# Softmax denominators of an attention layer inverted head by head, and an output projection without the products that spread them

## The chip, the cores and the metric

The kernel runs on one core of one Trainium2 chip. The metric is the device time of one execution in microseconds (us). The kernel before was timed three times: 942.28, 944.56 and 945.47 us, median 944.56 us.

## What is computed

The whole program is a graph attention layer over 1250 nodes and 20000 edges, followed by a dense block on the same 1250 rows of 512 numbers: causal attention with 8 heads of 64, an output projection, a gate over 8 experts, and the experts. The change touches the dense attention's end and the output projection:

```
scores = q @ k.T (causal)                     # per head, 64 wide
attn   = softmax(scores, axis=-1)
o      = attn @ v                             # [heads, rows, 64]
y      = o.reshape(rows, 512) @ Wo
gate   = softmax(y @ gate_W + gate_b)
```

The softmax's division is done late: the kernel forms exp(score - maximum), multiplies that with v, and also adds it up over the keys. The sum is one number for each head and row ("weight sum"), and o has to be multiplied by its inverse before it goes through Wo.

## The kernel before, in words

Rows are padded to NP = 1280, 10 tiles of P = 128. Everything here is held transposed: features on partitions, rows along the free axis. `OT` is [128, 4, 1280]: head h sits in column block h // 2, in the lower 64 partitions if h is even and in the upper 64 if it is odd.

`attend` (line 1241) walks through 24 slots: 8 heads times 3 chunks of queries (4, 4 and 2 tiles). TensorE's program is written out by hand. In slot s it makes the transposed scores of the slot (`keys`), the row scores of slot s + 2 of which VectorE takes the maxima (`score`), and the value products of slot s - 1 (`values`). Chunks 0, 1 and 2 have 4, 8 and 10 key tiles. The value product has the head's v in 64 columns and ones in the other 64, so its PSUM result `psO` (two buffers, used in turn) holds o in one half of the partitions and the weight sum, repeated 64 times, in the other half. ScalarE does the exponentials (line 1422). Two slots later it copies o to `OT` (line 1408) and one partition of the sums to `sum_rows` (line 1409), and counts `o_read`. VectorE does the maxima two slots ahead (`maxima`, line 1460; its last step for a chunk is line 1464), the masked spread of the maxima (`max_row`, line 1446), and, at each head's chunk 0, the split of the next head's q (`stage`, line 1437). GpSimd zeroes the diagonal blocks (`cut`, line 1363) and splits q, k and v of the next head.

SyncE's queue stores each head's sums to DRAM (line 1325). After the last head it loads all of them back as [128, 2, 40] (line 1328), and the block ends. No engine goes from one block to the next before all of them have ended.

`combine_heads` (line 1580) then has this order. VectorE inverts the sums (line 1686, 128 x 80). SyncE stores them to DRAM (line 1634), waits, and loads them as 8 rows of 1280 (line 1636), a partition for each head. The columns are handled in NS = 5 steps of 256. For each step `part` has TensorE multiply a 0/1 matrix with those 8 rows (line 1721), which puts every head's inverse on its 64 partitions in PSUM. VectorE multiplies OT by it (line 1696), ScalarE makes the high part of the result (line 1664) and VectorE the low part (line 1698). `product` is the projection: for each of 4 blocks of outputs 3 groups of 4 matrix products (line 1734), hi*hi, lo*hi and hi*lo, after which ScalarE and VectorE take the block out of PSUM in two parts (lines 1669 and 1705). `gate` is the small product with the gate's weights (line 1744). `in_steps` sets the order on every engine: part 0, part 1, product 0, then a loop over n = 1 to 3 of part n + 1, product n, gate n - 1, then product 4, gate 3, gate 4. ScalarE makes the high part of Wo (line 1657), VectorE its low part (line 1688). SyncE asks for the first two experts' weights (line 1639) behind the inverse's transfers.

`run_experts` follows, in a block of its own.

## Time and profile before

| | |
|---|---|
| profiled execution, its own time | 942.49 us |
| its span, first to last instruction | 940.7 us |
| mean granted TensorE clock | 0.916 |
| busy: TensorE, its weight loads, VectorE, ScalarE, GpSimd | 803.5, 642.8, 494.4, 267.2, 357.0 us |
| attention's end, last value product | about 642 us from the start |
| output projection's first product | 660.66 us |
| first expert's first product | about 707.7 us |

The columns of the rows shown further on: in a timeline the start in us, the duration in us, the engine (PE is TensorE's products, PEld its weight loads, SPq an issue on SyncE's queue), the line, the operation, what it writes and reads, how often, and in brackets how long the engine had been idle before it and what released it. Times are counted from the start of the span.

### The profile page before, as it was taken

The page shows a single profiled execution, that of the slowest core. Times are in us where ns is not written, and L with a number is a line of the kernel's source. Part 1 is how long each engine was busy: PE and PEld are TensorE (multiplying, and loading weights), DVE is VectorE, ACT ScalarE, POOL GpSimd, SP SyncE. Part 2 cuts the span into 40 slices and gives each one's busy share as a digit, 9 for nine tenths or more (in the row PEclk, how much of TensorE's full clock was granted, in tenths as well). Part 3 has the DMA queues.
Part 4 walks back from the last instruction along what each step waited for, and adds up shares of the span by engine and source line. Part 5 has one row for each costly group of instructions (what it writes and reads, how often), then busy time and mean ns, then how long its engine had stood idle before and what let it go on. Part 6 is the DMA issues. An engine that isn't in the chain of part 4 may idle for free. (4 is left out here: it accounts for less than half of the span.)

```text
span 940.7 us, 12133 instructions
## 1 busy us (share of the span) xinstructions
PE 803.5 (85%) x4129; PEld 642.8 (68%) x4129; DVE 494.4 (53%) x935; ACT 267.2 (28%) x527; POOL 357.0 (38%) x367
## 2 busy tenths in 40 slices
PE   5860797897885689994999999995998999999998
PEld 3540686676764468783677777773886888888886
DVE  5780888778875556757555555522435332222333
ACT  3420000000002433333345454552334123332221
POOL 1005777777770121104345555510204044432332
PEclk9975789798988799996899999997899899999999
DMA  7416798988883100001000000003003011011002
GB/s 183 184 57 163 240 317 282 297 262 291 278 239 114 68 1 0 0 1 45 0 1 2 1 1 1 1 1 96 1 1 93 0 46 46 4 41 45 0 1 109
DMA packets 51043, 82.59 MB, mean 88 GB/s; under 512 B 21300, under 2 KB 25396, under 8 KB 50994
## 3 DMA queue, kind: packets, MB, share of 16 engines
q0 software_dynamic: 12512, 41.61, 14.4%
q1 hardware_dynamic: 33088, 36.33, 11.8%
q10 hardware_dynamic: 5394, 4.03, 1.5%
q8 instruction: 27, 0.44, 0.2%
q14 instruction: 22, 0.18, 0.1%
HBM read 70.07 MB, written 11.88 MB: 87 GB/s over the span
## 5 line engine op out<-in xcount | busy, mean ns | idle before, releaser
L1923 DVE SCALAR_TENSOR_TENSOR X<-psum,gates,X 128x512 f32<-128x512 f32 x80 | 60.0, 751 | 146.9 <-PE psum L1955 146.9
L942 PE MATMUL psum<-G,onehot 128*128 128x260 f32 x468 | 119.9, 422 | 9.3 <-DVE G L868 9.3
L155 POOL DMA_INDIRECT G<-source_table,sources x109 | 109.9, 1008 | 41.2 <-issue 39.6
L942 PEld LDWEIGHTS psum<-G,onehot 128*128 128x128 f32 x468 | 98.4, 212 | 28.2 <-DVE G L868 10.7
L1842 POOL TENSOR_TENSOR hid_lo<-hid,hid_hi 128x1024 fp32r<-128x1024 f32 (+1 forms) x24 | 48.4, 2030 | 136.1 <-ACT hid_hi L1875 136.1
L1529 PE MATMUL psum<-Qs,K_hi 128*128 128x256 f32 (+3 forms) x176 | 89.7, 513 | 3.0 <-ACT PT L1422 2.8
L1460 DVE TENSOR_REDUCE part_max<-psum 128x1 f32<-128x512 f32 (+1 forms) x112 | 60.8, 580 | 45.6 <-PE psum L1510 40.6
L1545 PE MATMUL psum<-w_stage,Vs 128*128 128x512 f32 (+1 forms) x192 | 74.7, 485 | 0.1
L1872 ACT ACTIVATE hid<-psum,b_col 128x512 f32<-128x512 f32 (+1 forms) x48 | 29.5, 615 | 149.2 <-PE psum L1942 135.9
L868 DVE TENSOR_TENSOR G<-G 128x512 f32<-128x512 f32 x109 | 68.1, 691 | 0.9 <-ACT G L910 0.9
L1422 ACT ACTIVATE w_stage<-psum 128x512 f32<-128x512 f32 (+1 forms) x96 | 43.7, 471 | 58.1 <-PE psum L1530 57.7
L1510 PE MATMUL psum<-K_hi,Qs 128*128 128x512 f32 (+2 forms) x144 | 49.8, 399 | 8.3 <-ACT K_hi L1414 4.9
L1530 PE MATMUL psum<-queries_maxima,K_lo 128*128 128x256 f32 (+3 forms) x176 | 55.8, 323 | 0.0
L932 PE MATMUL psum<-window_rows,onehot_T 128*128 128x16 bf16 (+1 forms) x471 | 13.9, 170 | 45.6 <-DVE onehot_T L835 45.6
L1529 PEld LDWEIGHTS psum<-Qs,K_hi 128*128 128x128 f32 x176 | 34.3, 195 | 22.6 <-ACT w_stage L1422 7.3
L1363 POOL TENSOR_SCALAR_AFFINE_SELECT PT<-PT 128x128 f32<-128x128 f32 x48 | 13.7, 292 | 93.5 <-ACT PT L1422 92.3
L932 PEld LDWEIGHTS psum<-window_rows,onehot_T 128*128 128x128 bf16 (+1 forms) x471 | 13.1, 97 | 49.5 <-issue 31.7
L1545 PE MATMUL psum<-PT,Vs 128*128 128x256 f32 (+3 forms) x160 | 45.1, 397 | 0.0
L1530 PEld LDWEIGHTS psum<-queries_maxima,K_lo 128*128 128x128 f32 x176 | 34.4, 196 | 15.6 <-issue 11.8
L155 POOL DMA_INDIRECT s_then_sums_then_results<-source_table,sources x40 | 40.4, 1009 | 12.2 <-issue 12.2
L910 ACT ACTIVATE G<-shifted 128x56 f32<-128x56 f32 (+4 forms) x19 | 4.6, 244 | 141.9 <-DVE shifted L861 141.9
L1422 ACT ACTIVATE PT<-psum 128x256 f32<-128x256 f32 (+1 forms) x80 | 30.7, 394 | 47.1 <-PE psum L1530 47.1
(267 smaller groups left out, 1722.9 us busy)
## 6 DMA issues: line engine op xcount, KB each, us to landing
w_stage<-in_L_ffn_W_dram SPq DMA_DIRECT2D x16, 512.0 KB, 4.6
targets_row<-target_table SPq DMA_DIRECT2D x12, 416.0 KB, 10.5
held<-sums SPq DMA_DIRECT2D x13, 260.0 KB
sums<-flush SPq DMA_DIRECT2D x13, 260.0 KB, 3.9
source_table<-row SPq DMA_DIRECT2D x10, 260.0 KB, 2.1
sums<-zeros ACTq DMA_DIRECT2D x1, 2600.0 KB, 9.7
out_dram<-X SPq DMA_DIRECT2D x4, 512.0 KB
G<-source_table,sources POOLq DMA_INDIRECT x109, 4.3
```

The costliest lines, as they stand in the source:

```text
L155: nc.gpsimd.indirect_dma_start(G[0:ne, t, :], None, source_table, bass.IndirectOffsetOnAxis(ap=sources[0:ne, n:n + 1], axis=0)).then_inc(g ...
L868: nc.vector.tensor_tensor(by_head(G[u % SETS]), by_head(rows_of(u, k)), G[u % SETS][0:ne, t, D:ROW].rearrange("p (h o) -> p h o", o=1).bro ...
L942: last = nc.tensor.matmul(psN[b][i], onehot[o][0:ne, t, :], G[b][0:ne, t, i * HALF:(i + 1) * HALF], start=(t == 0), stop=(t == nt - 1))
L1422: nc.scalar.activation(PT[s % 2][kt][:, lo:hi], psK[n % 2][:, lo:hi], ACT.Exp).then_inc(weighed, 1)
L1460: nc.vector.tensor_reduce(to, region[s % REGIONS][:, 0:k1 - k0], X_AXIS, ALU.max, negate=True).then_inc(maxed, 1)
L1510: last = nc.tensor.matmul(region[s % REGIONS][:, a - k0:e - k0], Q[b][:, i * P:(i + 1) * P], K_hi[b][:, a:e], start=True, stop=not diagonal)
L1529: nc.tensor.matmul(out[:, lo:hi], K_hi[b][:, kt * P:(kt + 1) * P], Q[b][:, columns], start=True, stop=False)
L1530: nc.tensor.matmul(out[:, lo:hi], K_lo[b][:, kt * P:(kt + 1) * P], QM[b][:, columns], start=False, stop=True).then_inc(keyed, 1)
L1545: last = nc.tensor.matmul(psO[s % 2][:, lo:hi], Vs[h % 2][:, kt, :], PT[s % 2][kt][:, lo:hi], start=(kt == 0), stop=(kt == KEYS[c] - 1))
L1842: nc.gpsimd.tensor_tensor(hid_lo[:, :, n0:n1], hid[s][:, :, 0:n1 - n0], hid_hi[:, :, n0:n1].bitcast(F32), ALU.subtract).then_inc(hid_lo_re ...
L1872: nc.scalar.activation(hid[s][:, f, 0:n1 - n0], psH[(FC * s + f) % NB][:, 0:n1 - n0], ACT.Gelu_apprx_tanh, bias=b1_col[:, bass.ds(FC * e + ...
L1923: nc.vector.scalar_tensor_tensor(X[:, t, :], psE[t % NO][:, :], gates[:, t, bass.ds(e, 1)], X[:, t, :], ALU.mult, ALU.add).then_inc(mixed, 1)
```

## The change

1. In `attend`, SyncE's queue now handles a head at a time for heads 0 to 6: it stores the sums, loads them as 128 x 10, waits until VectorE has inverted them, stores them and loads them spread over the head's 64 partitions (64 x 1280, into space of QT that is free by then).
2. VectorE inverts the sums of head h - 2 at the end of its turn for (h, chunk 0), and multiplies OT of head h - 2 by the inverse (64 x 1280, `divide`) at the end of its turn for (h, chunk 2). After its loop it divides head 5, takes chunk 0 of head 7, inverts and divides head 6, and takes chunks 1 and 2 of head 7.
3. Head 7 goes another way: `last_results` inverts the 64 repeated sums in PSUM itself (64 x 512 or 64 x 256) and multiplies with the values in PSUM. ScalarE no longer copies head 7.
4. In `combine_heads` the inversion, both transfers, the 0/1 matrix, TensorE's spread products and VectorE's multiplication are gone. TensorE waits for high and low parts only where it uses them first. The high and low parts of the gate's weights are made after product 0, and TensorE waits for the low one there.

```diff
-SPREAD = KC * NP // P
+SPREAD = NP // P
@@ attend, SyncE
-                for h in range(H):
-                    j, b = h // 2, h % 2
-                    row = (1 - b) * DH
+                for h in range(H - 1):
+                    b = h % 2
+                    rows, others = halves(h)
                     sp.wait_ge(o_read, NC * (h + 1))
-                    sp.dma_start(sums_row[b:b + 1, j * NP:(j + 1) * NP], sum_rows[row:row + 1, :]).then_inc(sums_stored[b], 16)
-                for b in range(2):
-                    sp.wait_ge(sums_stored[b], 16 * (H // 2))
-                sp.dma_start(weight_sums[:, :, :], sums_row.rearrange("b (p k) -> p b k", k=SPREAD)).then_inc(sums_compact, 16)
-                sp.wait_ge(sums_compact, 16)
+                    sp.dma_start(sums_row[h:h + 1, :], sum_rows[others.start:others.start + 1, :]).then_inc(sums_stored[b], 16)
+                    sp.wait_ge(sums_stored[b], 16 * (h // 2 + 1))
+                    sp.dma_start(weight_sums[:, b, :], sums_row[h].rearrange("(p k) -> p k", k=SPREAD)).then_inc(sums_compact, 16)
+                    sp.wait_ge(inverted, h + 1)
+                    sp.dma_start(inverse_row[h].rearrange("(p k) -> p k", k=SPREAD), weight_sums[:, b, :]).then_inc(inverse_stored, 16)
+                    sp.wait_ge(inverse_stored, 16 * (h + 1))
+                    sp.dma_start(inverse[rows, :], inverse_row[h].partition_broadcast(DH)).then_inc(inverse_spread, 16)
@@ attend, ScalarE
-                        if s >= 2 and kt == RESULT_STEP[c]:
+                        if s >= 2 and kt == RESULT_STEP[c] and SLOTS[s - 2][0] < H - 1:
                             results(*SLOTS[s - 2])
-                for s in (len(SLOTS) - 2, len(SLOTS) - 1):
-                    results(*SLOTS[s])
@@ attend, VectorE
+                def invert_sums(h):
+                    dve.wait_ge(sums_compact, 16 * (h + 1))
+                    nc.vector.reciprocal(weight_sums[:, h % 2, :], weight_sums[:, h % 2, :]).then_inc(inverted, 1)
+                def divide(h):
+                    rows, _ = halves(h)
+                    dve.wait_ge(inverse_spread, 16 * (h + 1))
+                    nc.vector.tensor_tensor(OT[rows, h // 2, :], OT[rows, h // 2, :], inverse[rows, :], ALU.mult).then_inc(divided, 1)
+                def last_results(c):
+                    h, n = H - 1, len(CHUNKS[c]) * P
+                    rows, others = halves(h)
+                    q0, ps = CHUNKS[c][0] * P, psO[chunk_no(h, c) % 2]
+                    dve.wait_ge(attended, chunk_no(h, c) + 1)
+                    if c > 0:
+                        dve.wait_ge(o_read, chunk_no(h, c))
+                    nc.vector.reciprocal(last_inverse[rows, 0:n], ps[others, 0:n]).then_inc(last_inverted, 1)
+                    dve.wait_ge(last_inverted, c + 1)
+                    nc.vector.tensor_tensor(OT[rows, h // 2, q0:q0 + n], ps[rows, 0:n], last_inverse[rows, 0:n], ALU.mult).then_inc(o_read, 1)
@@ end of VectorE's loop over the slots
+                    if c == 0 and h >= 2:
+                        invert_sums(h - 2)
+                    if c == 2 and h >= 2:
+                        divide(h - 2)
+                divide(H - 3)
+                last_results(0)
+                invert_sums(H - 2)
+                divide(H - 2)
+                last_results(1)
+                last_results(2)
@@ combine_heads, SyncE
-                sp.wait_ge(inverse_ready, 1)
-                sp.dma_start(inverse_row.rearrange("b (p k) -> p b k", k=SPREAD), weight_sums[:, :, :]).then_inc(inverse_stored, 16)
-                sp.wait_ge(inverse_stored, 16)
-                sp.dma_start(inverse_rows[:, :], inverse_row.rearrange("b (j n) -> (b j) n", n=NP)).then_inc(rows_ready, 16)
@@ combine_heads, ScalarE (part, and behind product 0)
-                    act.wait_ge(divided, n + 1)
+                    act.wait_ge(gate_loaded, 32)
+                    nc.scalar.activation(gW_hi[:, :, :], gW[:, :, :], ACT.Copy).then_inc(gate_hi_ready, 1)
@@ combine_heads, VectorE
-                nc.vector.reciprocal(weight_sums[:, :, :], weight_sums[:, :, :]).then_inc(inverse_ready, 1)
-                    dve.wait_ge(spread, n + 1)
-                    nc.vector.tensor_tensor(OT[:, :, cols], psI, OT[:, :, cols], ALU.mult).then_inc(divided, 1)
-                in_steps(dve, part, product, lambda n: None)
+                in_steps(dve, part, product, lambda n: None, low_weights)
@@ combine_heads, TensorE
-                def part(n):
-                    if not (isinstance(n, int) and n == 0):
-                        pe.wait_ge(divided, n)
-                    for c in range(KC):
-                        last = nc.tensor.matmul(psI[:, c, :], select[:, c, :], inverse_rows[:, bass.ds(n * STEP, STEP)],
-                                                start=True, stop=True)
-                    last.then_inc(spread, 1)
                 def product(n):
                     if isinstance(n, int) and n == 0:
-                        pe.wait_ge(wo_lo_ready, 1)
-                    pe.wait_ge(ot_lo_ready, n + 1)
+                        pe.wait_ge(wo_hi_ready, 1)
+                    pe.wait_ge(ot_hi_ready, n + 1)
...
+                            if m == 0 and i == 1 and isinstance(n, int) and n == 0:
+                                pe.wait_ge(wo_lo_ready, 1)
+                            if m == 0 and i == 2:
+                                pe.wait_ge(ot_lo_ready, n + 1)
...
-                pe.wait_ge(gate_lo_ready, 1)
-                pe.wait_ge(select_ready, 2)
-                pe.wait_ge(rows_ready, 16)
-                in_steps(pe, part, product, gate)
+                in_steps(pe, lambda n: None, product, gate, lambda: pe.wait_ge(gate_lo_ready, 1))
```

## Rows read from the trace of the kernel before

**Rows 1.** Stretches: length, each engine's busy us (instructions), TensorE clock, DMA share, GB/s.

```profile
385.00:640.00 255.00, 237.92 (x1135) 176.06 (x1134) 136.02 (x246) 116.10 (x258) 94.54 (x134) 0.95 0.02 5
650.00:662.00 12.00, 8.79 (x22) 6.31 (x23) 4.50 (x5) 1.06 (x1) 0.00 (x0) 0.50 0.52 178
```

**Rows 2.** Timeline from the attention's end to the projection's start: start, us, engine, line.

```profile
642.92 0.21 SPq L1325 DMA_DIRECT2D sums_row<-s_then_sums_then_results  x1
644.20 0.39 SPq L1328 DMA_DIRECT2D weight_sums<-sums_row  x1
...
646.49 1.91 ACT L1657 ACTIVATE Wo_hi<-weights_ahead 128x2048 fp32r<-128x2048 f32 x1 [3.59 <-PEq L1317]
...
647.37 0.37 SPq L1634 DMA_DIRECT2D inverse_row<-weight_sums  x1
...
648.43 2.29 DVE L1688 TENSOR_TENSOR Wo_lo<-weights_ahead,Wo_hi 128x2048 fp32r<-128x2048 f32 x1 [1.27 <-ACT Wo_hi L1657]
649.69 0.30 SPq L1636 DMA_DIRECT2D inverse_rows<-inverse_row  x1
...
651.90 3.75 PE L1721 MATMUL psum<-inverse_rows,select_head 8*128 8x256 f32 x8 [9.80 <-DMA inverse_rows<-inverse_row]
...
656.94 1.06 ACT L1664 ACTIVATE OT_hi<-s_then_sums_then_results 128x1024 fp32r<-128x1024 f32 x1 [8.31 <-DVE s_then_sums_then_results L1696]
...
658.02 1.22 DVE L1698 TENSOR_TENSOR OT_lo<-s_then_sums_then_results,OT_hi 128x1024 fp32r<-128x1024 f32 x1 [1.12 <-ACT OT_hi L1664]
...
660.66 1.22 PE L1734 MATMUL psum<-OT_hi,Wo_hi 128*128 128x256 f32 x4
...
661.68 1.05 PE L1734 MATMUL psum<-OT_hi,Wo_lo 128*128 128x256 f32 x4
...
662.54 1.05 PE L1734 MATMUL psum<-OT_lo,Wo_hi 128*128 128x256 f32 x4
```

**Rows 3.** The same timeline, the projection's first steps.

```profile
668.98 1.99 PE L1721 MATMUL psum<-inverse_rows,select_head 8*128 x8
...
669.51 0.42 DVE L1705 TENSOR_TENSOR yT_lo<-psum,yT_hi 128x256 fp32r<-128x256 f32 x1 [1.01 <-ACT yT_hi L1669]
...
670.90 0.74 PE L1734 MATMUL psum<-OT_hi,Wo_hi 128*128 x4
...
678.24 1.99 PE L1721 MATMUL psum<-inverse_rows,select_head 8*128 x8
...
680.15 0.74 PE L1734 MATMUL psum<-OT_hi,Wo_hi 128*128 x4
```

**Rows 4.** A stretch of 2 us behind the projection's start.

```profile
666.00:668.00 2.00, 2.00 (x18) 2.00 (x18) 0.43 (x1) 0.73 (x2) 0.00 (x0) 0.98 0.00 0
```

**Rows 5.** VectorE's groups by line and shape: busy us, mean ns, idle before.

```profile
L1437 DVE TENSOR_TENSOR Qs<-QT,Qs 64x1280 fp32r<-64x1280 f32 x8 | 11.9, 1486 | 1.8 <-ACT Qs L1412 1.6
...
L1686 DVE RECIPROCAL weight_sums<-weight_sums 128x80 f32<-128x80 f32 x1 | 0.7, 653 | 19.4 <-PEq L1317 19.4
...
L1093 DVE RECIPROCAL s_then_sums_then_results<-s_then_sums_then_results 128x48 f32<-128x48 f32 x1 | 0.5, 453 | 0.0
```

**Rows 6.** Timeline of VectorE in the attention's last two heads.

```profile
614.28 0.16 DVE L1464 TENSOR_REDUCE neg_max<-part_max 128x4 f32<-128x8 f32 x1
616.88 1.29 DVE L1460 TENSOR_REDUCE part_max<-psum 128x1 f32<-128x512 f32 x2 [2.43 <-PE psum L1510]
...
626.73 0.41 DVE L1446 TENSOR_TENSOR queries_maxima<-psum,blocks 4x256 fp32r<-4x256 f32 x1 [5.55 <-PE psum L1519]
```

**Rows 7.** Timeline of SyncE's queue in the attention: heads 0 to 6, merged.

```profile
479.20 146.47 SPq L1325 DMA_DIRECT2D sums_row<-s_then_sums_then_results  x7
```

**Rows 8.** DMA issues: count, KB each, median us from issue to landing.

```profile
targets_row<-target_table SPq DMA_DIRECT2D x12, 416.0 KB, 10.5
...
s_then_sums_then_results<-sums SPq DMA_DIRECT2D x2, 260.0 KB, 2.9
```

**Rows 9.** Timeline of GpSimd beside VectorE's line 1437 (474.95 to 476.43).

```profile
475.76 0.83 POOL L1363 TENSOR_SCALAR_AFFINE_SELECT w_stage<-w_stage 128x128 f32<-128x128 f32 x1 [0.81 <-ACT w_stage L1422]
```

More of the change, by code:

```diff
@@ L121, in build @@
                           [room[:, NT * ROW + i * D:NT * ROW + (i + 1) * D] for i in range(3)])
-            attend(nc, sem, psum, ident, QT, KT, V, OT, sum_rows, stage[1:3], weight_sums, sums_row, weights_ahead, wo_loaded, Wo, masks)
+            attend(nc, sem, psum, ident, QT, KT, V, OT, sum_rows, stage[1:3], sums_row, inverse_row, weights_ahead, wo_loaded, Wo, masks)
         F = W1.shape[2]
@@ L132, in build @@
         weights_hi, weights_lo = sem("expert_weights_hi"), sem("expert_weights_lo")
-        combine_heads(nc, sem, carrier, psum, bank, OT, weight_sums, inverse_row, yT, logits, raw, parts, weights_loaded, weights_hi, weights_lo,
+        combine_heads(nc, sem, carrier, psum, bank, OT, yT, logits, raw, parts, weights_loaded, weights_hi, weights_lo,
                       weights_ahead, wo_loaded, gate_W, gate_b, W1, W2)
@@ L1238, in _, with attend @@
                 transpose_heads(NT - 1, 1)
-def attend(nc, sem, psum, ident, QT, KT, V, OT, sum_rows, stage, weight_sums, sums_row, Wo_raw, wo_loaded, Wo, masks):
+def attend(nc, sem, psum, ident, QT, KT, V, OT, sum_rows, stage, sums_row, inverse_row, Wo_raw, wo_loaded, Wo, masks):
     ctx = ExitStack()
@@ L1272, in attend @@
         MOST = -(-NT * P // REGION)
+        weight_sums = sb("weight_sums", [P, 2, SPREAD])
+        last_inverse = QT[:, 1, :]
+        inverse = QT[:, 0, :]
         part = [sb(f"part_max{b}", [P, CQ, MOST]) for b in range(2)]
@@ L1284, in attend @@
         sums_stored = [sem(f"sums_stored{b}") for b in range(2)]
-        sums_compact = sem("sums_compact")
+        sums_compact, inverted, inverse_stored, inverse_spread, last_inverted, divided = (
+            sem("sums_compact"), sem("sums_inverted_of_head"), sem("inverse_stored"), sem("inverse_spread"), sem("last_inverted"), sem("divided"))
         region = [psum[:, n * REGION:(n + 1) * REGION] for n in range(REGIONS)]
@@ L1577, in _, with combine_heads @@
                     values(len(SLOTS) - 1, n)
-def combine_heads(nc, sem, carrier, psum, bank, OT, weight_sums, inverse_row, yT, logits, raw, parts, weights_loaded, weights_hi, weights_lo,
+def combine_heads(nc, sem, carrier, psum, bank, OT, yT, logits, raw, parts, weights_loaded, weights_hi, weights_lo,
                   Wo_raw, wo_loaded, gate_W, gate_b, W1, W2):
@@ L1601, in combine_heads @@
         gate_hi_ready, gate_lo_ready = sem("gate_hi_ready"), sem("gate_lo_ready")
-        inverse_ready, rows_ready = sem("inverse_ready"), sem("inverse_rows_ready")
-        selecting, select_ready = sem("selecting"), sem("select_ready")
-        inverse_stored = sem("inverse_stored")
-        spread, divided = sem("inverse_spread"), sem("o_divided")
         ot_hi_ready, ot_lo_ready = sem("ot_hi_ready"), sem("ot_lo_ready")
@@ L1642, in _ @@
             def _(pool):
-                step = Chain(pool, selecting)
-                step(nc.gpsimd.memset(select[:, :, :], 0.0))
-                for b in range(2):
-                    half = select[:, :, b * DH:(b + 1) * DH]
-                    nc.gpsimd.affine_select(out=half, in_=half, compare_op=ALU.not_equal, fill=1.0, base=-b * KC,
-                                            pattern=[[-1, KC], [0, DH]], channel_multiplier=1).then_inc(select_ready, 1)
                 for w in range(2):
@@ L1706, in product, with low_weights @@
                                                 ALU.subtract).then_inc(y_lo_ready, 1)
-                in_steps(dve, part, product, lambda n: None)
+                def low_weights():
+                    dve.wait_ge(gate_hi_ready, 1)
+                    nc.vector.tensor_tensor(gW_lo[:, :, :], gW[:, :, :], gW_hi[:, :, :].bitcast(F32), ALU.subtract).then_inc(gate_lo_ready, 1)
+                dve.wait_ge(wo_hi_ready, 1)
+                nc.vector.tensor_tensor(Wo_lo[:, :, :], Wo_raw[:, :, :], Wo_hi[:, :, :].bitcast(F32),
+                                        ALU.subtract).then_inc(wo_lo_ready, 1)
+                in_steps(dve, part, product, lambda n: None, low_weights)
             @block.tensor
```

15 lines of the change are left out of this document (2 added, 13 removed).

## Prediction, made before the result was known

> **What bounds the kernel now.** I read the busy time by stretch first. From 385 to 640 us TensorE works 237.92 of 255 us at a granted clock of 0.95 [rows 1]: the attention is TensorE's, and nothing that other engines gain there is time gained. Between attention and projection TensorE has no such hold: in 650 to 662 it is busy 8.79 of 12 us, but at clock 0.50, the lower of its two levels, 1.2 GHz [rows 1], and with products that only spread numbers. So I took the timeline of the hand-over. The last sums leave at 642.92, the load behind them is issued at 644.20, all engines start the next block near 646.5, the inverse goes out at 647.37 and comes back from 649.69, TensorE had been idle 9.80 us when its first spread product starts at 651.90, and the first useful product starts at 660.66 [rows 2]. Those 14.2 us from 646.5 to 660.66 are one serial chain. The second place is each later step: the spread products run from 668.98 and the useful ones go on at 670.90; again 678.24 and 680.15 [rows 3].
>
> **The change, part by part.** I count from T, the moment at which the engines enter the projection's block: 646.5 before.
>
> *Start of product 0.* Before it came 14.2 us after T. Now it needs Wo's high part and OT's high part, both on ScalarE: 1.91 + 1.06 [rows 2], with 0.1 for hand-overs 3.1 us. Gain 11.1.
>
> *Stalls in product 0.* TensorE now starts ahead of the low parts. At the low clock a group of four products takes 0.86 (661.68 to 662.54 [rows 2]). The first ends at T + 4.0. Wo's low part starts when ScalarE has finished, at T + 1.95, and takes 2.29: with the hand-over T + 4.3, a stall of 0.35. The second group ends at T + 5.15; OT's low part, 1.22 behind Wo's on VectorE, is there at T + 5.55, a stall of 0.4. Together 0.75 lost.
>
> *Product 0 itself.* Before, from 660.66 to 668.98, it took 8.3 us [rows 2, 3], partly at the low clock: in 666 to 668 the clock is at 0.98, the upper level, 2.4 GHz [rows 4]. TensorE had done spread products from 651.90 on without the clock rising. Whether products that start 8.8 us sooner after a shorter idle time see an earlier or a later rise, no row shows. Bounds: 8.3 as before, and 12 groups at 0.86, 10.3, if the clock stays low throughout. I take the middle, 9.3: 1.0 lost, 0 to 2.
>
> *The gate's weights.* TensorE now waits for their low part behind product 0. VectorE's last subtraction of product 0 ended at 669.93, 0.95 after TensorE was through [rows 3]; the small copy runs on ScalarE beside it, and a small subtraction with its hand-over adds 0.25. So TensorE idles 1.2 us (0.95 to 1.6), where before spread products took 1.92 [rows 3]. Gain 0.7. Queued behind this wait on TensorE is product 1, so the 1.2 us count in full.
>
> *The other two spread products.* The loop ran them three times; the first is settled above. 678.24 to 680.15 is 1.9 us of TensorE's own time [rows 3], and TensorE is the bound of this stretch: in each step of 9.25 us (670.90 to 680.15 [rows 3]) ScalarE and VectorE have one 1.06 and one 1.22 piece and four small ones each. Gain 2 x 1.9 = 3.8. With VectorE's 128 x 1024 multiplication gone nothing new is late. The experts' weights are asked for sooner after T than before, so the first one's arrival stays hidden behind product 0.
>
> Sum with T unchanged: -11.1 + 0.75 + 1.0 - 0.7 - 3.8 = -13.85.
>
> *Where T goes.* Now VectorE's tail decides it, no longer SyncE's load. Its prices: a reciprocal of 128 x 48 took 453 ns and of 128 x 80 653 ns [rows 5], so 6.25 ns an element on a base of 153 ns. That gives 0.22 for 128 x 10, 3.35 for 64 x 512 and 1.75 for 64 x 256. These two come out of PSUM and reach six times beyond the rows, so the price is an extrapolation; 3.2 to 3.6 for the larger. A multiplication of 64 x 1280 costs 1.49, as line 1437 does [rows 5]; of 64 x 512 by share 0.65, of 64 x 256 0.35. The store of the inverse and the wait for it take 2.3 (647.37 to 649.69 [rows 2]). The spreading load moves 64 rows of 5 KB, 320 KB; it isn't in the trace. Bounds of issue to landing: below, 1.8 if it took no longer than what lay between a load's issue and the block's end (644.20 to about 646 [rows 2]); above, 10.5, as for the 416 KB spread load of the edge stage [rows 8], which ran beside heavy traffic. The nearest row in size on a quieter queue is 260 KB in 2.9 [rows 8], and the attention moves 5 GB/s [rows 1]: I take 3.0.
>
> Step by step: VectorE's turn for head 7, chunk 0 ends at 621.2 (626.73 less 5.55 idle [rows 6]), and it inverts head 5 there. SyncE's store and wait: issue of the spreading load at 623.8, landed 626.8. `max_row` runs at 626.73 to 627.14 [rows 6], so dividing head 5 starts at 627.2 and ends at 628.7. Chunk 0 of head 7: 3.35 + 0.65 + 0.2 for waits, 632.9. Head 6's sums left by 625.67 (479.20 + 146.47 [rows 7]) and are long loaded; inverted 633.1. Store, wait 635.5; spread 638.6; divided 640.1. Chunk 1: 644.3. Chunk 2 (its values are ready before 642.92 [rows 2]): 646.6. Block change 0.45: T = 647.1, against 646.5. Loss 0.6. With a landing of 1.8 it is -0.6; above 3.3 every us of landing counts twice, once for head 5 and once for head 6: a landing of 5.5 gives about +5.
>
> *VectorE's and SyncE's work inside the attention.* Six divisions of 1.49 and six inversions of 0.22 on VectorE. The division comes behind line 1464, which ends at 614.44, in front of the 2.43 us in which VectorE waits for TensorE until 616.88 [rows 6]; it fits with 0.9 to spare. The inversion falls ahead of the longer gap. Queued behind each are the maxima of the slot after next, and TensorE waits for those; but the wait for the spread load ends some 10 us before it is asked for (for head 4: inverted about 598.4, which is 24.4 before 621.2 + 1.5; landed 603.8, needed 614.4). SyncE's queue issues five transfers a head in 24.4 us (146.47 / 6 [rows 7]) with waits of 2 us between; the next head's store is late by at most 5 us and its slot has no reader before the next turn. ScalarE's removed copies of head 7 weren't on the path. I take 0 (-0.3 to +6, a us each head, if the cover fails).
>
> Against this change a contention counts. GpSimd's diagonal cut costs 0.29 alone; beside VectorE's 64 x 1280 subtraction it took 0.83 and ended just behind it [rows 9]. The division is such an instruction. The Trainium skill ("SBUF — State Buffer", on port contention) says that a two-input VectorE operation out of SBUF and a GpSimd operation that reads SBUF exclude each other for a whole instruction; by that rule, the trace agrees. The price: a division from 614.5 to 616.0 holds the cut due about 615.8 for 0.2 us, and its reader on TensorE comes over 1 us later. It changes no term.
>
> Total: -13.85 + 0.6 = -13.25. The profiled execution took 942.49 us (span 940.7), which gives 929.2; it lies 2.1 below the median of the three runs, 944.56, so on the median's footing 931.3. That is my number.
>
> **The rivals.**
> A. The spreading load is slow, 5 to 8 us, with TensorE's projection as forecast: T moves by 4 to 10 us, time 935 to 941. For it: the edge stage's 10.5 us. Against: that ran with the DMA engines most of the time full.
> B. Slower than before. The same load lands as the edge stage's did. VectorE stands in its queue before the division of head 5 and again before head 6, with chunks 0 to 2 of head 7 behind it. The gain of 13.25 is used up at a landing of 3.3 + 13.25 / 2 = 9.9 us; at 10.5 T is 1.2 later than break-even, 946, and more if head 7's value products then wait for their PSUM buffer.
> C. VectorE's extra work in the attention isn't covered: 1 us a head, six heads, 937; to cancel the whole gain it would take 2.2 a head, more than the instructions' own 1.7. For it: the cover has only 0.9 spare. Against: VectorE waits for TensorE, not the reverse, at both places that rows 6 show.
> D. The clock stays low through product 0, or another low stretch appears among the experts because all stages begin at another moment: 1 to 4 us, 932 to 935; it can also vanish, 928.
> E. The serial chain wasn't the bound (TensorE then waits for Wo or the experts' weights as long): no change, 944.5. Wo was loaded long before, and its high part took only 1.91 [rows 2], so I hold it nearly excluded.
> F. The reciprocals of head 7 cost more than rows 5 let expect, as they read PSUM and are six times longer. At eight passes of line 1437's 1.16 ns an element (1486 / 1280 [rows 5]), 9.3 ns, the 1280 elements of the three together take 11.9 in place of 8.4 us: T 3.5 later, 935. Against: 6.25 ns an element between 48 and 80 [rows 5]. The Trainium skill ("VectorE: DVE Perf Modes", where it explains the eight slices) gives the reciprocal a repeat count of 8; rows 5 come out at 5.4 of line 1437's elements.
>
> **How the numbers follow.** Forecast with D's variations 0.73, A 0.10, C 0.06, B 0.04, E 0.03, F 0.04. Range: below, a landing of 1.8 (-1.2), the upper clock (-1), a vanished low stretch or the spread of the runs (-2): 927. Above, it takes in half of A and C: 937. About 0.15 is left out. A difference of 0.3% (2.8 us) is what a measurement can tell from none: faster 0.92 (forecast, A, C and F without their worst), same 0.04, slower 0.04.
>
> **What would show it.** The first line-1734-like product about 3 us after the block change and no 8-row products; TensorE idle about 1.2 us before product 1; steps of about 7.2 us in place of 9.25; VectorE's reciprocals of 64 x 512 at 3.35 us; the block change near 647; each head still 24.4 us. Wrong it would be if the spreading load landed later than 5 us, if the per-head period grew, or if product 0 started later than T + 4.

## Result and the profile after

The changed kernel took 927.22 us (median of 6 runs, 923.98 to 928.57) against 942.76 us for the kernel before, which had been run three times more by then. The ratio, taken over the single runs, is 0.9825, 95% interval 0.9802 to 0.9848; the quotient of the two medians is 0.9835. Two later sets, of five runs each, with their own runs of before beside them, gave 0.9821 (0.9799 to 0.9844) and 0.9824 (0.9795 to 0.9853). A sixth run of the second of them, at 954.11 us and a granted clock of 0.837 where the others have 0.917 to 0.924, is left out as slow. So the change makes the kernel about 1.75% faster, 15.5 to 17 us. The number on record, 931.3, was 4.1 too high. The measured time lies at the lower end of its range, 927: the median is 0.2 above it, and by the ratio, 0.9825 of 942.76, the time is 926.3, just under it.

The page of the changed kernel, its first part:

```profile
span 923.2 us, 12062 instructions
...
PE 787.6 (85%) x4089; PEld 631.5 (68%) x4089; DVE 509.0 (55%) x949; ACT 263.7 (29%) x521; POOL 357.2 (39%) x364
```

TensorE has 40 instructions and 16 us of busy time less. VectorE has 15 us more: the change moves work onto an engine that had room for it. This profiled execution took 924.97 us, 2.25 below its own median, so its span of 923.2 shows the gain against 940.7 somewhat larger (17.5) than the medians do (15.5).

The hand-over, in the timeline of the changed kernel (lines have moved: 1494 and 1496 are `last_results`, 1485 `divide`, 1480 `invert_sums`, 1673 Wo's high part, 1676 and 1703 OT's parts, 1741 the projection, 1715 the gate's low part). It answers to [rows 2]:

```profile
626.16 0.41 DVE L1449 TENSOR_TENSOR queries_maxima<-psum,blocks 4x256 fp32r<-4x256 f32 x1 [5.42 <-PE psum L1552]
626.61 1.49 DVE L1485 TENSOR_TENSOR s_then_sums_then_results<-s_then_sums_then_results,QT 64x1280 f32<-64x1280 f32 x1
628.01 3.35 DVE L1494 RECIPROCAL QT<-psum 64x512 f32<-64x512 f32 x1
631.40 0.69 DVE L1496 TENSOR_TENSOR s_then_sums_then_results<-psum,QT 64x512 f32<-64x512 f32 x1
632.12 0.22 DVE L1480 RECIPROCAL weight_sums<-weight_sums 128x10 f32<-128x10 f32 x1
...
632.37 0.32 SPq L1332 DMA_DIRECT2D inverse_row<-weight_sums  x1
633.77 0.45 SPq L1334 DMA_DIRECT2D QT<-inverse_row  x1
...
637.38 1.48 DVE L1485 TENSOR_TENSOR s_then_sums_then_results<-s_then_sums_then_results,QT 64x1280 f32<-64x1280 f32 x1 [5.04 <-DMA QT<-inverse_row]
638.90 3.35 DVE L1494 RECIPROCAL QT<-psum 64x512 f32<-64x512 f32 x1
642.28 0.69 DVE L1496 TENSOR_TENSOR s_then_sums_then_results<-psum,QT 64x512 f32<-64x512 f32 x1
643.08 1.75 DVE L1494 RECIPROCAL QT<-psum 64x256 f32<-64x256 f32 x1
644.87 0.43 DVE L1496 TENSOR_TENSOR s_then_sums_then_results<-psum,QT 64x256 f32<-64x256 f32 x1
...
645.60 1.91 ACT L1673 ACTIVATE Wo_hi<-weights_ahead 128x2048 fp32r<-128x2048 f32 x1 [8.49 <-PEq L1320]
...
648.55 1.19 PE L1741 MATMUL psum<-OT_hi,Wo_hi 128*128 128x256 f32 x4 [7.02 <-ACT OT_hi L1676]
649.88 1.23 PE L1741 MATMUL psum<-OT_hi,Wo_lo 128*128 128x256 f32 x4
651.02 1.22 PE L1741 MATMUL psum<-OT_lo,Wo_hi 128*128 128x256 f32 x4
652.04 1.06 PE L1741 MATMUL psum<-OT_hi,Wo_hi 128*128 128x256 f32 x4
```

VectorE waits 5.04 us for the spreading load of head 6 (the bracket at 637.38) and then works through to 645.30; the block changes at 645.60. The first useful product comes 2.95 us later, where before it came 14.2 us after the change. What the steps became, in the same timeline, against [rows 3]:

```profile
656.76 0.64 PE L1741 MATMUL psum<-OT_lo,Wo_hi 128*128 128x256 f32 x4
658.84 0.76 PE L1741 MATMUL psum<-OT_hi,Wo_hi 128*128 x4 [1.44 <-DVE gate_lo L1715]
...
666.08 0.64 PE L1741 MATMUL psum<-OT_hi,Wo_hi 128*128 x4
...
673.22 0.64 PE L1741 MATMUL psum<-OT_hi,Wo_hi 128*128 x4
```

The bracket in the second row is the new wait: TensorE idles 1.44 us for the gate's low part. After it the steps take 7.24 and 7.14 us, where they took 9.25.

**Where the time went, by stage.** Four moments cut each trace: the start of the last value products (V, the row of 12 at the attention's end), the block change (T, start of Wo's high part), the start of product 1, and the first expert's first product.

| kernel | first sums to V | V to T | T to product 1 | product 1 to experts | experts to the end |
|---|---|---|---|---|---|
| before | 160.35 | 6.94 | 24.41 | 36.82 | 232.98 |
| changed | 160.11 | 6.61 | 13.24 | 32.62 | 231.74 |
| changed, 2nd trace | 160.12 | 6.71 | 13.78 | 32.62 | 232.16 |
| changed, 3rd trace | 160.11 | 6.63 | 13.82 | 32.61 | 232.23 |

The first column starts at SyncE's first store of sums (479.20 in the kernel before) and holds 7 of the 8 heads. In the changed kernel it repeats to 0.01 us, while the start of that store itself moves by 2 us from one trace to the next (478.88 and 480.50 in two traces of the same changed kernel). Nothing the change touches lies ahead of it. From V to the experts the gain is 68.17 - 52.47 = 15.7 us, and 15.1 in each of the other two traces; the attention gives 0.24, the experts about 1.

### The profile page after: what moved, and what is told of

Same layout as the page of the kernel before. It is cut to its first block and busy times, and to the rows that moved or that the text cites. A ratio compares the mean times of both kernels' runs of the same rounds, so it can differ in the third digit from the quotient of the medians.

```text
span 923.2 us, 12062 instructions
## 1 busy us (share of the span) xinstructions
PE 787.6 (85%) x4089; PEld 631.5 (68%) x4089; DVE 509.0 (55%) x949; ACT 263.7 (29%) x521; POOL 357.2 (39%) x364
## 5 line engine op out<-in xcount | busy, mean ns | idle before, releaser
L941 PE MATMUL psum<-G,onehot 128*128 128x260 f32 x468 | 116.3, 412 | 9.7 <-DVE G L867 9.7
L941 PEld LDWEIGHTS psum<-G,onehot 128*128 128x128 f32 x468 | 95.2, 206 | 28.2 <-DVE G L867 12.1
L1368 POOL TENSOR_SCALAR_AFFINE_SELECT PT<-PT 128x128 f32<-128x128 f32 x48 | 14.2, 306 | 91.5 <-ACT PT L1427 90.3
L941 PE MATMUL psum<-s_then_sums_then_results,onehot 128*128 128x260 f32 (+1 forms) x160 | 42.1, 428 | 4.7 <-DVE s_then_sums_then_results L867 4.7
```

Of the source, the lines that this page charges most:

```text
L941: last = nc.tensor.matmul(psN[b][i], onehot[o][0:ne, t, :], G[b][0:ne, t, i * HALF:(i + 1) * HALF], start=(t == 0), stop=(t == nt - 1))
```

## Experiments

Each kernel is the changed one with the edit shown. Times are medians, beside the control of the same set: 925.65 us (ratio 0.9821) for the first, 927.63 (0.9824) for the set of "eight more multiplications", "three" and "four edits". The set of "gate's weights earlier", "order of VectorE's tail" and "TensorE kept busy", and that of "one more multiplication", ran without the control and are read by their traces and ratios.

**The control.** 

> The changed kernel itself, as the control for what follows. Both theories: 0.980 to 0.985 of the kernel before, that is 924 to 929 us against about 943.

 It came out at 925.65 us, and for the later set: 

> The changed kernel once more, as the control on this chip. Both theories: 924 to 928 us.

 That gave 927.63. Both as expected; their stages are in the table above.

**Head 7 through DRAM.**

```diff
-                for h in range(H - 1):
+                for h in range(H):
-                        if s >= 2 and kt == RESULT_STEP[c] and SLOTS[s - 2][0] < H - 1:
+                        if s >= 2 and kt == RESULT_STEP[c]:
                             results(*SLOTS[s - 2])
+                for s in (len(SLOTS) - 2, len(SLOTS) - 1):
+                    results(*SLOTS[s])
...
-                last_results(0)
                 invert_sums(H - 2)
                 divide(H - 2)
-                last_results(1)
-                last_results(2)
+                invert_sums(H - 1)
+                divide(H - 1)
```

> Undoes one part: head 7 goes through DRAM like the other heads, no reciprocals out of PSUM. Theory (taking head 7 off the transfer chain is a large part of the gain): its sums are copied by about 641.8, then store 1.3, load 1.7, inversion 0.3, store 1.4, spreading load 3.6, division 1.5, block change 0.3: projection's block from about 652 instead of 645.6, the run 6 to 7 us slower than the changed kernel. Rival (VectorE's long reciprocals, 8.4 us, cost as much as the transfers would): within 2 us of the changed kernel.

Measured: 934.09 us, ratio 0.9916 (0.9896 to 0.9936), 8.4 slower than the control; V to T is 13.45 us in place of 6.71, 6.7 more, which is the theory's 6 to 7. The rest of the 8.4 is the movement of the start (480.04 against 478.91) and the spread of the runs. VectorE and SyncE's queue in this kernel's timeline show why:

```profile
643.52 0.24 SPq L1328 DMA_DIRECT2D sums_row<-s_then_sums_then_results  x1
644.77 0.33 SPq L1330 DMA_DIRECT2D weight_sums<-sums_row  x1
646.60 0.32 SPq L1332 DMA_DIRECT2D inverse_row<-weight_sums  x1
648.15 0.45 SPq L1334 DMA_DIRECT2D QT<-inverse_row  x1
...
651.80 1.49 DVE L1487 TENSOR_TENSOR s_then_sums_then_results<-s_then_sums_then_results,QT 64x1280 f32<-64x1280 f32 x1 [5.24 <-DMA QT<-inverse_row]
```

Four transfers and a division lie bare, 9.8 us from 643.52 to 653.29. The reciprocals out of PSUM are expensive (8.45 us for head 7), but most of them run beside TensorE's work or the transfers of head 6: in the changed kernel VectorE ends 3.8 us behind TensorE's last value product (641.53 to 645.30), here 10.6 us (642.69 to 653.29). The rival falls. ScalarE copies head 7 again in this kernel, and from the first sums to V it takes 160.11 us, as in the changed one.

**Spread products put back into the loop steps.**

```diff
+                def part(n):
+                    if isinstance(n, int):
+                        return
+                    for c in range(KC):
+                        nc.tensor.matmul(psI[:, c, :], select[:, c, :], inverse_rows[:, bass.ds(n * STEP, STEP)],
+                                         start=True, stop=True)
...
-                in_steps(pe, lambda n: None, product, gate, lambda: pe.wait_ge(gate_lo_ready, 1))
+                in_steps(pe, part, product, gate, lambda: pe.wait_ge(gate_lo_ready, 1))
```

(`n` is a plain number only outside the loop, so `part` adds its products in the three loop steps alone. In this kernel GpSimd also fills both inputs with zeros at the start of the block, and TensorE waits for that first.)

> Puts the four 8-row products back into each of the three loop steps of the projection, on zeros, with nobody reading them. Theory (TensorE bounds these steps): 1.9 us a step, 5.7 us slower than the changed kernel, steps of 9.1 instead of 7.14 us. Rival (what the removed steps cost was VectorE's multiplication and its handshakes, not TensorE's time): under 2 us slower.

Measured: 932.99 us, ratio 0.9908 (0.9883 to 0.9933), 7.3 slower. From T to the experts it takes 53.83 us against 46.40 in the control: 7.4. Steps are 9.24 us apart (670.23 to 679.47 between two spreads), as the theory said, and the rival falls. The three groups of spread products account for about 5.9 of it (1.8, 2.0 and 2.1). The rest is the clock. The stretches of this kernel, columns as in [rows 1]:

```profile
659.00:661.00 2.00, 1.49 (x7) 1.31 (x8) 0.25 (x2) 2.00 (x3) 1.16 (x1) 1.00 0.00 0
661.00:663.00 2.00, 2.00 (x14) 1.67 (x13) 1.16 (x1) 0.64 (x1) 2.00 (x2) 0.88 0.03 8
663.00:665.00 2.00, 2.00 (x11) 2.00 (x10) 0.72 (x2) 0.38 (x1) 2.00 (x1) 0.50 0.00 0
665.00:667.00 2.00, 2.00 (x15) 2.00 (x15) 0.27 (x1) 0.38 (x1) 0.53 (x1) 0.77 0.02 4
```

The granted clock is at the lower level for 0.48 of the 2 us from 661 (0.88), for all of the next two and for 0.92 of the 2 us after that (0.77), 3.4 us in all. What TensorE did before it fell was to idle 1.24 us for the gate's low part, then 1.9 us of 8-row products, then 1.1 us of full-height ones. No such fall is in the projection of the three traces of the changed kernel, which idles 1.4 us there and has no 8-row products, nor in that of the kernel before, which has the 8-row products without the idle time. The groups in this stretch are 0.85 us apart where they are 0.48 elsewhere, and the step with the fall is 1.5 us longer than the next (10.72 against 9.24): 5.9 and 1.5 make the 7.4.

**Every spreading load twice.**

```diff
-                    sp.dma_start(inverse[rows, :], inverse_row[h].partition_broadcast(DH)).then_inc(inverse_spread, 16)
+                    sp.dma_start(inverse[rows, :], inverse_row[h].partition_broadcast(DH)).then_inc(spread_once, 16)
+                    sp.wait_ge(spread_once, 16 * (h + 1))
+                    sp.dma_start(inverse[rows, :], inverse_row[h].partition_broadcast(DH)).then_inc(inverse_spread, 16)
```

> Every head's spreading load is done twice, one behind the other, so it lands about 3.6 us later. Theory (in the tail a later landing counts for head 5 and for head 6; head 5 has 0.8 us of slack): 2.8 + 3.6 = 6.4 us slower than the changed kernel, heads in the attention as long as before. Rival 1 (only head 6 counts): 3.6. Rival 2 (the attention's heads are held up as well): over 10 us.

Measured: 932.15 us, ratio 0.9899 (0.9874 to 0.9924), 6.5 slower; V to T 14.14 us, 7.4 more; first sums to V 160.12, unchanged. The delay counts once for head 5 and once for head 6, and not at all inside the attention. Both rivals fall. VectorE in this kernel's timeline:

```profile
629.51 1.49 DVE L1488 TENSOR_TENSOR s_then_sums_then_results<-s_then_sums_then_results,QT 64x1280 f32<-64x1280 f32 x1 [3.40 <-DMA QT<-inverse_row]
...
635.02 0.22 DVE L1483 RECIPROCAL weight_sums<-weight_sums 128x10 f32<-128x10 f32 x1
644.46 1.48 DVE L1488 TENSOR_TENSOR s_then_sums_then_results<-s_then_sums_then_results,QT 64x1280 f32<-64x1280 f32 x1 [9.21 <-DMA QT<-inverse_row]
```

VectorE waits for the load (the bracket) 3.40 us ahead of head 5's division and 9.21 ahead of head 6's; in the changed kernel it waits not at all and 5.04. The 7.4 are 1.0 more than the theory's 6.4, as one more load with its wait cost 4.2 us at head 6 (9.21 less 5.04) and not 3.6, and at head 5 the same less its slack of 0.8.

**Eight more multiplications ahead of each division.**

```diff
...
+                        for _ in range(2):
+                            for a in range(0, NP, 320):
+                                e = min(a + 320, NP)
+                                extra_step(nc.vector.tensor_tensor(scratch[rows, 0:e - a], OT[rows, (h - 2) // 2, a:e], inverse[rows, a:e], ALU.mult))
                         divide(h - 2)
```

> Before each of the five divisions inside the attention VectorE does eight more multiplications of 64 x 320 into a scratch tile, each waiting for the one before, together about 4 us a head, where the changed kernel leaves it 1.0 us idle. Theory (the cover is just that idle time): VectorE's maxima come 3 us late in each of five heads and TensorE waits for most of it, 8 to 15 us slower than the changed kernel. Rival (TensorE has more slack than VectorE's idle time says, since scores are made ahead): under 2 us slower.

Measured: 964.38 us, ratio 1.0224 (1.0199 to 1.0248), 36.8 slower than the control, far past the theory's 8 to 15. The direction is the theory's; the size isn't. The timelines of VectorE and GpSimd in this kernel:

```profile
519.96 6.96 DVE L1526 TENSOR_TENSOR scratch<-s_then_sums_then_results,QT 64x320 f32<-64x320 f32 x8
...
522.59 1.42 DVE L1526 TENSOR_TENSOR scratch<-s_then_sums_then_results,QT 64x320 f32<-64x320 f32 x1
...
522.25 1.41 POOL L1378 CAST Qs<-QT 64x1280 fp32r<-64x1280 f32 x1
523.61 1.51 POOL L1379 CAST K_hi<-KT 64x1280 fp32r<-64x1280 f32 x1
525.18 1.39 POOL L1380 CAST K_hi<-KT 64x1280 fp32r<-64x1280 f32 x1
...
529.08 0.80 PE L1552 MATMUL psum<-K_hi,Qs 128*128 128x512 f32 x1 [5.84 <-DVE part_max L1465]
```

The eight take 6.96 us, not 4. A median one lasts 0.49 us, but from 522.25 on GpSimd prepares the next head, and there a multiplication of VectorE lasts 1.42, three of the eight: the two engines take turns, each copy of GpSimd (1.25 us where it runs alone) and each multiplication of VectorE waiting for the other. VectorE is then 5.9 us late, and TensorE waits 5.84 for a maximum. The clock does the rest. Stretches of this kernel and, last, of the changed one, columns as in [rows 1]:

```profile
524.00:526.00 2.00, 0.00 (x0) 0.00 (x0) 1.93 (x3) 0.59 (x2) 1.94 (x2) 0.93 0.00 0
526.00:528.00 2.00, 0.00 (x0) 0.00 (x0) 1.97 (x2) 0.00 (x0) 1.93 (x3) 0.50 0.00 0
...
532.00:534.00 2.00, 2.00 (x12) 1.65 (x11) 0.93 (x2) 0.38 (x1) 0.29 (x1) 0.86 0.00 0
481.00:681.00 200.00, 170.33 (x780) 123.83 (x779) 122.20 (x200) 80.50 (x188) 75.78 (x99) 0.91 0.05 13
479.00:639.00 160.00, 157.34 (x776) 114.71 (x775) 91.69 (x161) 79.13 (x184) 66.71 (x98) 1.00 0.06 16
```

While TensorE waits, the granted clock falls to the lower level at 525.7 (0.93 in its stretch) and is back at 532.6 (0.86); the 3.5 us of work from 529.08 on at half speed cost about 1.7. SyncE's stores of the inverse are 31.9 us apart there (504.18 and 536.08) instead of 24.35: 7.55 more, the 5.84 and the 1.7. So past the cover a us cost more than a us here, for two reasons: part of the added work runs into GpSimd's, and TensorE's wait is followed by a stretch at the lower clock.

**One more multiplication ahead of each division.**

```diff
...
+                        for _ in range(1):
+                            for a in range(0, 320, 320):
+                                e = min(a + 320, NP)
+                                extra_step(nc.vector.tensor_tensor(scratch[rows, 0:e - a], OT[rows, (h - 2) // 2, a:e], inverse[rows, a:e], ALU.mult))
```

> As the kernel with eight more multiplications a head, but with one of them (0.87 us with its wait, against 1.03 us that VectorE has idle there). Theory (the idle time is the cover, up to its end and not past it): no cost; from the first head's sums on SyncE's queue to the last value products 160.1 us, as in every run of the changed kernel. Rival (each us on VectorE is passed on to TensorE, since eight more cost more than their excess over the idle time): 0.9 us in each of five heads, 164.5 us.

Measured: 926.40 us, ratio 0.9825 (0.9797 to 0.9853), and 160.12 us from the first sums to V. No cost. The instruction took 0.49 us, less than the 0.87 expected, and half of the idle time is left in this kernel's timeline:

```profile
613.55 0.47 DVE L1526 TENSOR_TENSOR scratch<-s_then_sums_then_results,QT 64x320 f32<-64x320 f32 x1
614.06 1.49 DVE L1487 TENSOR_TENSOR s_then_sums_then_results<-s_then_sums_then_results,QT 64x1280 f32<-64x1280 f32 x1
616.06 1.29 DVE L1465 TENSOR_REDUCE part_max<-psum 128x1 f32<-128x512 f32 x2 [0.51 <-PE psum L1552]
```

The rival falls. The two runs together say that VectorE's idle time at this place is a cover: inside it work is free, far beyond it TensorE stands. Where exactly it ends, no run shows, as none lies between half of the idle time and 5.9 us past it.

**Gate's weights earlier.**

```diff
             part(1)
+            early()
             product(0)
...
-                def first_weights():
+                def gate_high():
                     act.wait_ge(gate_loaded, 32)
                     nc.scalar.activation(gW_hi[:, :, :], gW[:, :, :], ACT.Copy).then_inc(gate_hi_ready, 1)
...
-                in_steps(dve, part, product, lambda n: None, low_weights)
+                in_steps(dve, part, product, lambda n: None, early=low_weights)
```

> The high and low parts of the gate's weights are made behind the first two parts of OT instead of behind product 0. Theory (TensorE's 1.44 us of idle time ahead of product 1 is this wait): 1.4 us faster than the changed kernel. Rival (TensorE would then wait at the same place for ScalarE, which is busy with the first expert's weights): no difference.

Measured: 927.05 us, ratio 0.9838 (0.9819 to 0.9856), no gain against the controls' 0.982. In the trace the stage does gain: T to product 1 is 12.06 us against 13.24 to 13.82, and TensorE goes on without a gap:

```profile
659.16 0.64 PE L1744 MATMUL psum<-OT_lo,Wo_hi 128*128 128x256 f32 x4
659.64 0.64 PE L1744 MATMUL psum<-OT_hi,Wo_hi 128*128 x4
```

So the rival falls too: TensorE doesn't wait for anything else there. The 1.4 us are below what five runs resolve (the interval is 3.5 us wide); in this trace the experts' stage took 232.86 us, the longest of any changed kernel, which hides it, and V to T is 7.08 us in place of 6.61 to 6.71.

**Order of VectorE's tail.**

```diff
+                invert_sums(H - 2)
                 last_results(0)
-                invert_sums(H - 2)
                 divide(H - 2)
```

> VectorE inverts head 6 before it takes chunk 0 of head 7, so that the transfers run beside the 3.35 us reciprocal. Theory (the order of VectorE's tail costs it 5.0 us of waiting): division of head 6 starts near 634 instead of 637.4, then the tail is bound by TensorE's last value product (641.5) plus 2.2 us, the block changes 1.5 us sooner, 1.5 us faster. Rival (the sums of head 6 aren't there yet, the wait moves ahead of chunk 0): no gain.

Measured: 923.77 us, ratio 0.9793 (0.9772 to 0.9814); V to T 5.09 us, 1.5 to 1.6 less than in the changed kernel, as expected. Now TensorE releases the last two chunks, and not the transfer. VectorE in this kernel's timeline:

```profile
635.58 1.48 DVE L1485 TENSOR_TENSOR s_then_sums_then_results<-s_then_sums_then_results,QT 64x1280 f32<-64x1280 f32 x1 [1.29 <-DMA QT<-inverse_row]
638.94 3.35 DVE L1494 RECIPROCAL QT<-psum 64x512 f32<-64x512 f32 x1 [1.88 <-PE psum L1578]
...
643.41 1.75 DVE L1494 RECIPROCAL QT<-psum 64x256 f32<-64x256 f32 x1 [0.39 <-PE psum L1578]
```

**TensorE kept busy at the hand-over.**

```diff
+                pe.wait_ge(maxed, NPC * H)
+                for _ in range(4):
+                    nc.tensor.matmul(region[0], ident[:, :], X[:, 0, :], start=True, stop=True)
@@ start of the projection's block
+                for _ in range(3):
+                    nc.tensor.matmul(bank[0], ident[:, :], X[:, 0, :], start=True, stop=True)
```

> Adds TensorE work that nobody reads where it is idle: four 128x512 products of the identity with X behind the last value product, three at the start of the projection's block. Theory (the low clock at product 0 comes from TensorE's idle time at the hand-over): clock at the upper level through product 0, which then takes about 5.8 us plus 1.5 of stalls instead of 8.7, 1.4 us faster. Rival (the clock falls anyhow, and the added products at the low clock hold up product 0): 0 to 3 us slower.

Measured: 925.75 us, ratio 0.9827 (0.9807 to 0.9848): no difference in the medians. In the traces the clock does what the theory says. The stretches of this kernel, columns as in [rows 1]:

```profile
640.00:652.00 12.00, 10.31 (x37) 5.89 (x35) 9.55 (x7) 3.81 (x3) 0.00 (x0) 1.00 0.26 73
```

and of the changed kernel:

```profile
640.00:652.00 12.00, 4.84 (x21) 4.03 (x20) 9.59 (x7) 3.81 (x3) 0.00 (x0) 0.66 0.37 112
652.00:660.00 8.00, 6.56 (x47) 6.36 (x46) 1.89 (x6) 3.72 (x8) 1.04 (x1) 0.87 0.26 97
```

The clock stays at 1.00 instead of falling, and T to product 1 is 11.89 us against 13.24 to 13.82. The gain is 1.4 to 1.9 and no more, since at full speed TensorE waits longer for the low parts of Wo and OT: block 0 takes 3.05 us with two waits of 0.62 and 0.40, where without waits three groups take 1.44.

**Three and four edits together.** The three are gate early, tail order and warm. The fourth splits Wo's first quarter ahead of the rest:

```diff
-                nc.scalar.activation(Wo_hi[:, :, :], Wo_raw[:, :, :], ACT.Copy).then_inc(wo_hi_ready, 1)
+                nc.scalar.activation(Wo_hi[:, :, 0:P], Wo_raw[:, :, 0:P], ACT.Copy).then_inc(wo_hi_ready, 1)
...
+                    if isinstance(n, int) and n == 0:
+                        nc.scalar.activation(Wo_hi[:, :, P:D], Wo_raw[:, :, P:D], ACT.Copy).then_inc(wo_hi_ready, 1)
```

(the same on VectorE for the low part, with one wait more on TensorE, and three and one unread products in place of four and three)

> Three edits at once: gate weights' parts ahead of product 0, head 6 inverted ahead of chunk 0 of head 7, and unread TensorE products at the hand-over. Each took 1.4 to 1.6 us from its own stage in the traces. Theory (they act on three different stages and add): 4.5 us off the way from the last value product to the first expert's product, 3 to 5 us faster than the changed kernel. Rival (the low clock only moves to the experts' stage and gives it back): under 2 us faster.

Three edits: 922.43 us, ratio 0.9775 (0.9752 to 0.9799), 5.2 under the control. V to the experts: 49.09 us against 53.06, 4.0 less where 4.5 was expected. V to T gained only 0.4 of the 1.5: TensorE's four unread products ran to 646.97 and were now the last thing in the block.

> As the kernel with three edits, and besides the first quarter of Wo is split into its parts ahead of the rest, so that product 0 can start about 1.3 us sooner and stalls less; fewer unread products (three and one). Theory: another 2 us off, 5 to 7 us faster than the changed kernel. Rival (with TensorE started sooner it waits for Wo's low part in block 1 instead): no gain over the three edits.

Four edits: 920.16 us, ratio 0.9756 (0.9734 to 0.9778), 7.5 under the control, 46.64 us from V to the experts, 6.4 less. This is the fastest version, 2.4% under the kernel before. ScalarE and TensorE in its timeline:

```profile
646.51 0.63 ACT L1677 ACTIVATE Wo_hi<-weights_ahead 128x512 fp32r<-128x512 f32 x1 [7.28 <-PEq L1320]
...
648.19 0.72 PE L1757 MATMUL psum<-OT_hi,Wo_hi 128*128 128x256 f32 x4 [0.26 <-issue]
...
651.32 0.73 PE L1757 MATMUL psum<-OT_hi,Wo_lo 128*128 128x256 f32 x4 [0.71 <-DVE Wo_lo L1715]
```

Product 0 starts 1.7 us behind the block change. The rival has a part of the truth, TensorE waits 0.71 us for Wo's low part in block 1, but the gain is larger.

## Why the prediction was right in kind and too high in number

The mechanism held: the serial chain and the spread products were the time that could be taken. Two terms of the sum were mis-sized and the footing was too high, all to the same side. Product 0 was put at 9.3 us and took 7.9 to 8.5. T was put 0.6 us later and came 0.2 to 0.3 sooner, mainly as the store of the inverse was priced at 2.3 by a row of eight times its size and took 1.4. By its own steps:

- **The serial chain is what goes.** Held. T to product 1 fell from 24.41 to 13.2 to 13.8 us. The forecast for it was 14.35 (3.1 + 0.75 + 9.3 + 1.2).
- **Start of product 0, 3.1 us after T.** 2.95.
- **Stalls, 0.75.** Block 0 took 3.49 us (648.55 to 652.04) against 2.73 in the kernel before, also at the low clock (660.66 to 663.39): 0.76.
- **Product 0 itself, 9.3 as the middle of 8.3 and 10.3.** This step failed. Without its stalls it took 7.9 in the profiled trace (648.55 to 657.24, less 0.76) and 8.5 in the two controls. The clock rose near 654.0, 655.5 and 657.0 in the three, 5.5 to 6.8 us after product 0 had started, and in the kernel before near 666.1, 5.4 us after it had started [rows 4]; the 8.8 us ahead of it, 8-row products with 1.32 us of idling between, had brought no earlier rise. The value was near the lower bound. Mis-sized by 0.8 to 1.4; the middle was taken for want of a row, and where in the bounds the time fell was not foreseen.
- **The gate's wait, 1.2.** 1.6 from the end of product 0 (657.24) to 658.84. Mis-sized by 0.4 the other way. The stage's experiment shows that the wait isn't needed.
- **The other spread products, 3.8.** 4.2 (36.82 to 32.6).
- **T, 0.6 later.** This step failed too. It came 0.3 sooner, counted from V (0.2 and 0.3 in the controls): mis-sized by 0.8 to 0.9. Of VectorE's tail nearly every price held: reciprocals of 3.35 and 1.75 us as extrapolated from [rows 5], multiplications of 0.69 and 0.43 for 0.65 and 0.35, and the spreading load landed in 3.6 for 3.0. What failed is the store of the inverse: 2.3 was taken from the store of 128 x 80, while the one of 128 x 10 needed 1.4 (632.37 to 633.77). The slower landing took 0.6 of that back; a block change of 0.3 for 0.45 and hand-overs a few tenths shorter make up the rest. The division of head 5 began right behind `max_row`, as forecast.
- **The attention's extra work, 0.** Held to 0.01 us: 160.11 or 160.12 in every changed kernel with at most one more multiplication. The 0.24 less than before was not forecast. ScalarE's copies of head 7 are not the cause, as the kernel that has them again also takes 160.11; the cause stays open.
- **The contention that spoke against the change.** No term moved, as said. The Trainium skill ("SBUF — State Buffer", on port contention) states that VectorE's two-input instruction out of SBUF and GpSimd's instruction that reads SBUF exclude each other for a whole instruction; by that rule, the trace agrees, and the run with eight more multiplications shows the price when it isn't hidden, 1.42 us for an instruction of 0.49.
- **The footing.** 931.3 was 944.56 less 13.25. With six runs the median of before is 942.76: 1.8 of the 4.1 us. Of the other 2.3 the traces of the two controls show 2.1: -0.8 for T, -0.15 for the start, -0.8 for product 0, -0.4 for the spread products, +0.4 for the gate's wait and nothing for the stalls make -1.8 from V to the experts (15.1 gained, 13.25 forecast), and the attention adds -0.24. The experts' stage, for which the sum had nothing, is another 0.8 shorter in these traces, which the medians do not show to that size; the two agree to about 0.6 us.

The range's lower end was built from a fast landing, the upper clock and a vanished low stretch, but around a centre that was already high by two terms and by its footing, and all three errors had the same sign. Of what the range was widened for, the faster landing did not come and the earlier clock came in part; that the result lies so near its end, and not well outside, is in part luck. Of the rivals, A (slow load) and B (slower by it) fail with the landing of 3.6 us; the doubled load shows that their arithmetic, counting the landing twice, was right. C fails in the changed kernel, and the run with eight more multiplications shows it real once the cover is gone. D, the clock, happened, to the fast side. E and F fail: nothing took the chain's place, and the reciprocal's price is 6.25 ns an element out of PSUM as well. The Trainium skill ("VectorE: DVE Perf Modes", where it explains the eight slices) gives a repeat count of 8 there; 3.35 us for 512 elements is 5.6 of line 1437's elements each, so the measurement decides.

The experts' stage took 231.5 to 232.9 us in the changed kernels and 232.98 before. In the three traces of the changed kernel and in that of before it has a stretch at the low clock early on: 3.4 us in the profiled one (712.1 to 715.5) and 6.8 in the third (711.6 to 718.5), for the same code, and 6.8 in the kernel before (727.5 to 734.4). How much of the stage's 1.2 us belongs to the change stays open.

## What to carry to other kernels

When a value is needed only after a stage, see whether its serial round trips can be taken while that stage runs, head by head, and give only the last piece a direct way, even an expensive one: 8.45 us of reciprocals, mostly beside other work, beat four transfers by 6.7 us. Price a small transfer by a row of its own size. Before work is put on a helping engine, find its idle time in front of the instruction that the bound engine waits for: 0.49 us in 1.03 of idle time was free to 0.01 us, and eight such pieces, 3.9 us by themselves, cost 7.6 us a head.

## What the runs showed of the hardware that was not expected

- VectorE's two-input multiplications and GpSimd's copies, both in SBUF, take turns: 0.49 us became 1.42 beside GpSimd's copies, and the copies 1.25 became 1.39 to 1.51.
- Before, 8.8 us of 8-row products with 1.32 us of idling between, ahead of product 0, left the clock at 0.50; and with 1.9 us of them behind 1.24 us of idling it fell from 1.00 to 0.50 in the middle of the projection. The same products without the idling before them (668.98 to 670.90 in the kernel before) left it at 1.00.
- A wait of 5.84 us inside the attention let the clock fall to 0.50, and the first 3.5 us of work behind it ran at that level.
- Unread full-size products through the hand-over kept the clock at 1.00, with no cost but the time by which they end last.
- A store of 128 x 10 numbers and the wait for it took 1.4 us, one of 128 x 80 took 2.3.
